# Adding the experts' weighted rows by index to a sum in DRAM, in place of gathering them per token

**Profiler page.** One profiled execution on the slowest core, in us unless ns is written; L12 is line 12 of the kernel. 1 busy time (PEld: TensorE's weight loads), 2 busy tenths in 40 slices (PEclk: granted clock), 3 DMA queues, 4 the chain that ended last, 5 costly groups with the idle time before them and its releaser, 6 DMA issues. The chain is left out here.

```text
span 2714.0 us, 45226 instructions
## 1 busy us (share of the span) xinstructions
PE 2240.5 (83%) x15785; PEld 1258.2 (46%) x15785; DVE 1892.7 (70%) x5810; ACT 1507.3 (56%) x3172; POOL 348.9 (13%) x349
## 2 busy tenths in 40 slices
PE   5766299999999999999999999999576129999930
PEld 2433144444444444444444444444265028999920
DVE  4432298998899989999899989997055426666632
ACT  2333047787777777787778877877401014444410
POOL 0000000101101101110000000000042550000044
PEclk9888579999899989999899989998887559999965
DMA  4776860431432343244143233111152034434349
GB/s 133 241 225 222 188 195 10 81 64 31 67 65 43 55 73 48 42 73 72 18 80 64 34 64 65 18 18 15 31 163 75 22 120 138 136 128 135 103 90 112
DMA packets 176607, 241.34 MB, mean 89 GB/s; under 512 B 22628, under 2 KB 138030, under 8 KB 167072
## 3 DMA queue, kind: packets, MB, share of 16 engines
q1 hardware_dynamic: 166816, 212.11, 33.4%
q0 software_dynamic: 9600, 26.80, 4.9%
HBM read 151.02 MB, written 92.80 MB: 90 GB/s over the span
## 5 line engine op out<-in xcount | busy, mean ns | idle before, releaser
L632 ACT ACTIVATE probs<-s_banks 128x512 f32<-128x512 f32 (+3 forms) x2560 | 1184.5, 538 | 350.7 <-PE s_banks L585 192.2
L669 DVE TENSOR_REDUCE rowmax<-m_banks 128x1 f32<-128x512 f32 x1536 | 966.1, 683 | 107.2 <-PE m_banks L596 100.3
L596 PE MATMUL m_banks<-ks,qs 48*128 48x512 f32 (+3 forms) x2560 | 825.3, 444 | 70.3 <-DMA vs<-v_scratch 64.4
L585 PE MATMUL s_banks<-qs,ks 50*128 50x512 f32 (+3 forms) x2560 | 859.5, 434 | 19.0 <-ACT probs L632 11.4
L612 PE MATMUL v_bank<-probs,vs 128*32 128x512 f32 (+3 forms) x5120 | 633.4, 568 | 0.4 <-ACT probs L632 0.4
L585 PEld LDWEIGHTS s_banks<-qs,ks 50*128 50x128 f32 x2560 | 417.9, 192 | 400.1 <-ACT probs L632 364.9
L596 PEld LDWEIGHTS m_banks<-ks,qs 48*128 48x128 f32 x2560 | 412.4, 195 | 338.9 <-DVE rowmax L669 135.2
L666 DVE CUSTOM_DVE_ANT_0 unused<-m_banks,c_maskq 128x128 bf16<-128x128 f32 (+3 forms) x1024 | 464.6, 486 | 72.2 <-issue 69.1
L1257 PE MATMUL e_banks<-w_parts,hid_parts 128*128 128x256 f32 x1536 | 188.8, 284 | 1.1 <-DVE hid_parts L1176 1.1
L1257 PEld LDWEIGHTS e_banks<-w_parts,hid_parts 128*128 128x128 f32 x1536 | 185.4, 192 | 1.7 <-DVE hid_parts L1176 1.7
L1242 PE MATMUL e_banks<-xinT,w_parts 128*128 128x512 f32 x768 | 179.3, 393 | 5.1 <-DVE w_parts L1155 5.1
(11 more groups left out here) (166 smaller groups left out, 1551.6 us busy)
## 6 DMA issues: line engine op xcount, KB each, us to landing
w<-in_L_ffn_fc_w SPq DMA_DIRECT2D x32, 1024.0 KB, 5.1
q_scratch<-parts SPq DMA_DIRECT2D x64, 256.0 KB
k_scratch<-parts SPq DMA_DIRECT2D x64, 256.0 KB
v_scratch<-vt SPq DMA_DIRECT2D x64, 256.0 KB, 4.1
qs<-q_scratch SPq DMA_DIRECT2D x32, 512.0 KB, 11.9
ks<-k_scratch SPq DMA_DIRECT2D x32, 512.0 KB, 14.0
vs<-v_scratch SPq DMA_DIRECT2D x32, 512.0 KB, 21.4
qs<-q_scratch SPq DMA_DIRECT2D x32, 256.0 KB, 12.1
```

The lines of the kernel that those rows point to most:

```text
L585: ins = pe.matmul(bank, ks[rows, slot, h // 2, k * P:(k + 1) * P], qs[rows, slot, h // 2, q * CH + first:(q + 1) * CH], start=True, stop=n ...
L596: pe.matmul(room(("M", NM * group + n))[:, 0:width], qs[rows, slot, h // 2, t * P:(t + 1) * P], ks[rows, slot, h // 2, c * CH:c * CH + wid ...
L632: act.activation(probs[:, n % PR, 0:width], s_banks[:, (NS * group + n) % SRING, 0:width], ACT.Exp, scale=SCALE).then_inc(p_ready, 1)
L669: dve.tensor_reduce(out, scores, AX.X, ALU.max).then_inc(m_used, 1)
```

**Timings so far.**

| what | us |
|---|---|
| median of 3 runs | 2706.0 |
| lowest and highest | 2705.56, 2712.88 |
| the profiled execution's own time | 2715.6 |
| its span | 2714.0 |

**Reference program.**

```python
xt = layer_norm(hidden, ln2_w, ln2_b).reshape(T, D)
logits = xt @ router_w
probs = jax.nn.softmax(logits, axis=-1)
...
m1 = m1 * (loc1 < C)
m2 = m2 * (loc2 < C)
g1 = (probs * m1).sum(-1)
g2 = (probs * m2).sum(-1)
denom = jnp.maximum(g1 + g2, jnp.finfo(jnp.float32).eps)
g1, g2 = (g1 / denom, g2 / denom)
...
dispatch = d1 + d2
combine = g1[:, None, None] * d1 + g2[:, None, None] * d2
xin = jnp.einsum('tec,td->ecd', dispatch, xt)
h = jax.nn.gelu(jnp.einsum('ecd,edf->ecf', xin, fc1_w) + fc1_b[:, None, :], approximate=False)
eout = jnp.einsum('ecf,efd->ecd', h, fc2_w) + fc2_b[:, None, :]
eout = eout * (1.0 - MOE_TOKEN_DROPOUT)
moe_out = jnp.einsum('tec,ecd->td', combine, eout).reshape(b, s, D)
return resid + moe_out
```

**Change tried.** A row of `xin_scratch` becomes 264 values wide: behind the 256 of the token stand its number and the number of its row of gates. Rows that nothing is scattered to name a spare row behind the sum (16 fills in stage b write these, in place of 8). Stage d stores `base` to `sum_scratch` in DRAM, and the gates of all tokens and experts to `gates_scratch`. In stage e, GpSimd gathers the 16 gates of each of the expert's 512 rows by index (4 transfers), multiplies the expert's output by them (4 products), and adds the rows by index to `sum_scratch` with 4 indirect transfers that accumulate; these wait until those of the expert before have landed. The store to `eout_scratch` is gone. Stage f is a copy of `sum_scratch` to the output.

```diff
+ROW = D + 8
+TOKEN, GATES = D, D + 1
+SPARE = CAP
...
+            empty = rden[:, 0:CAP // P * ROW].rearrange("p (j r) -> p j r", r=ROW)
+            pool.iota(empty[:, :, TOKEN].bitcast(I32), [[P, CAP // P]], base=T, channel_multiplier=1).then_inc(rden_set, 1)
+            pool.wait_ge(rden_set, 2)
...
-            fill = xin_dram.rearrange("(f p r) d -> f p (r d)", f=FILLS, p=P)
-            for n in range(FILLS):
-                pool.dma_start(fill[n], rden[:, :]).then_inc(filled, 16)
+            slots = xin_dram.rearrange("(e j p) d -> e p j d", e=E, p=P)
+            for e in range(E):
+                pool.dma_start(slots[e], empty).then_inc(filled, 16)
...
+        @block.sync
+        def _(sp):
+            tiles = sum_dram[0:T, :].rearrange("(t p) d -> p t d", p=P)
+            for n in range(4):
+                cut = slice(n * NTILE // 4, (n + 1) * NTILE // 4)
+                sp.dma_start(tiles[:, cut], base[:, cut, :]).then_inc(base_stored, 16)
+            sp.wait_ge(gates_ready, 1)
+            sp.dma_start(gates_dram.rearrange("(p t) e -> p (t e)", p=P),
+                         all_gates[:, :, :].rearrange("p t e -> p (t e)")).then_inc(gates_stored, 16)
+            sp.wait_ge(base_stored, 16 * 4)
+            sp.wait_ge(gates_stored, 16)
...
+            pool.iota(xt[:, :, TOKEN].bitcast(I32), [[P, NTILE]], base=0, channel_multiplier=1).then_inc(named, 1)
+            pool.iota(xt[:, :, GATES].bitcast(I32), [[1, NTILE]], base=0, channel_multiplier=NTILE).then_inc(named, 1)
+            pool.memset(xt[:, :, GATES + 1:ROW], 0.0).then_inc(named, 1)
+            pool.wait_ge(named, 3)
...
-            settle(dve.tensor_tensor(gates[:, :, :], gates[:, :, :], one[:, :].unsqueeze(1).to_broadcast([P, 2, NTILE]), ALU.mult))
+            settle(dve.tensor_tensor(work[:, :, :], kept[0][:, :, :], kept[1][:, :, :], ALU.add))
+            settle(dve.tensor_tensor(work[:, :, :], work[:, :, :], probs[:, :, :], ALU.mult))
+            dve.tensor_tensor(all_gates[:, :, :], work[:, :, :], wide(one[:, :]), ALU.mult).then_inc(gates_ready, 1)
...
-            with pool.Fori(0, E // 2) as i:
-                for u in range(2):
-                    e = i * 2 + u
-                    pool.wait_ge(added, e * 2 + 4)
-                    dst = eout_dram[bass.ds(e * CAP, CAP), :].rearrange("(j p) d -> p j d", p=P)
-                    pool.dma_start(dst, eout[:, u]).then_inc(stored[u], 16)
+            for e in range(E):
+                i, u = e // 2, e % 2
+                pool.wait_ge(named, e + 1)
+                for j in range(CAP // P):
+                    pool.indirect_dma_start(out=gate_rows[:, u, j, :], out_offset=None, in_=gates_dram,
+                                            in_offset=bass.IndirectOffsetOnAxis(ap=names[:, e, j, 1:2], axis=0)).then_inc(gated[u], 16)
+                pool.wait_ge(gated[u], TURN * (i + 1))
+                pool.wait_ge(added, e * 2 + 4)
+                for j in range(CAP // P):
+                    pool.tensor_scalar(scaled[:, u, j, :], eout[:, u, j, :], gate_rows[:, u, j, e:e + 1], None,
+                                       ALU.mult).then_inc(weighed, 1)
+                pool.wait_ge(weighed, (e + 3) * (CAP // P))
+                if e > 0:
+                    pool.wait_ge(summed[1 - u], TURN * (i + u))
+                for j in range(CAP // P):
+                    pool.indirect_dma_start(out=sum_dram, out_offset=bass.IndirectOffsetOnAxis(ap=names[:, e, j, 0:1], axis=0),
+                                            in_=scaled[:, u, j, :], in_offset=None, compute_op=ALU.add).then_inc(summed[u], 16)
             for u in range(2):
-                pool.wait_ge(stored[u], 16 * E // 2)
+                pool.wait_ge(summed[u], TURN * (E // 2))
...
+                dve.wait_ge(rows_in[u % 2], i * 16 + 16 * (1 + u // 2))
+                dve.tensor_copy(names[:, bass.ds(e, 1)], xin[:, u % 2, :, TOKEN:GATES + 1].bitcast(U32).unsqueeze(1)).then_inc(named, 1)
...
-                dve.wait_ge(stored[u], i * 16)
+                dve.wait_ge(weighed, e * (CAP // P) + CAP // P)
...
-        @block.gpsimd
-        def _(pool):
-            for t in range(NTILE):
-                if t >= RING:
-                    pool.wait_ge(total_ready, t - RING + 1)
-                for n in range(2):
-                    pool.indirect_dma_start(out=rows[:, t % RING, n, :], out_offset=None, in_=eout_dram,
-                                            in_offset=bass.IndirectOffsetOnAxis(ap=gather_row[:, n, t:t + 1], axis=0))\
-                        .then_inc(gathered[t % RING], 16)
-
-        @block.vector
-        def _(dve):
-            for t in range(NTILE):
-                r = t % RING
-                dve.wait_ge(gathered[r], 32 * (t // RING + 1))
-                dve.scalar_tensor_tensor(out=half[:, r, :], in0=rows[:, r, 0, :], scalar=gates[:, 0, t:t + 1],
-                                         in1=base[:, t, :], op0=ALU.mult, op1=ALU.add).then_inc(half_ready, 1)
-                dve.wait_ge(half_ready, t + 1)
-                if t >= RING:
-                    dve.wait_ge(stored[r], 16 * (t // RING))
-                dve.scalar_tensor_tensor(out=total[:, r, :], in0=rows[:, r, 1, :], scalar=gates[:, 1, t:t + 1],
-                                         in1=half[:, r, :], op0=ALU.mult, op1=ALU.add).then_inc(total_ready, 1)
+        dst = out.rearrange("b s d -> (b s d)").rearrange("(n p w) -> n p w", n=PIECES, p=P)
+        src = sum_dram[0:T, :].rearrange("t d -> (t d)").rearrange("(n p w) -> n p w", n=PIECES, p=P)
...
-            for t in range(NTILE):
-                sp.wait_ge(total_ready, t + 1)
-                sp.dma_start(out_tiles[t], total[:, t % RING, :]).then_inc(stored[t % RING], 16)
-            for r in range(RING):
-                sp.wait_ge(stored[r], 16 * (NTILE // RING))
+            for n in range(PIECES):
+                sp.dma_start(dst[n], src[n]).then_inc(stored, 16)
+            sp.wait_ge(stored, 16 * PIECES)
...
-    xin_dram = nc.dram_tensor("xin_scratch", [E * CAP, D], F32).ap()
-    eout_dram = nc.dram_tensor("eout_scratch", [E * CAP, D], F32).ap()
+    xin_dram = nc.dram_tensor("xin_scratch", [E * CAP, ROW], F32).ap()
+    gates_dram = nc.dram_tensor("gates_scratch", [T, E], F32).ap()
+    sum_dram = nc.dram_tensor("sum_scratch", [T + SPARE, D], F32).ap()
```

More of the change, by code:

```diff
@@ L22 @@
 U32 = mybir.dt.uint32
+I32 = mybir.dt.int32
 P = 128
@@ L381, in stage_b @@
     ONES = 16 * SLOTS * 2 * PARTS
-    FILLS = E * CAP * D // P // S
     FFN = B * HG
@@ L483, in spread @@
                 else:
-                    sp.wait_ge(filled, 16 * FILLS)
+                    sp.wait_ge(filled, 16 * E)
                 for h in range(GH):
@@ L760, in _ @@
                     pool.wait_ge(xt_ready, c + 1)
-                    pool.tensor_copy(xt[:, bass.ds(i * (2 * TPC) + u * TPC, TPC), :], xt_now[:, u]).then_inc(xt_kept, 1)
+                    pool.tensor_copy(xt[:, bass.ds(i * (2 * TPC) + u * TPC, TPC), 0:D], xt_now[:, u]).then_inc(xt_kept, 1)
         @block.vector
@@ L890, in stage_d @@
 def stage_d(nc, scratch, const, keep):
-    xin_dram, = scratch
-    xt, logits, gates, gather_row = keep
+    xin_dram, gates_dram, sum_dram = scratch
+    xt, base, logits = keep
     with ExitStack() as ctx:
@@ L916, in stage_d @@
         one, two, denom = sb("d_one", flat), sb("d_two", flat), sb("denom", flat)
+        gates, all_gates = sb("gates", [P, 2, NTILE]), sb("all_gates", cube)
         scatter_row = [sb(f"scatter_row{n}", flat, U32) for n in range(2)]
@@ L924, in stage_d @@
         ids_ready = sem("ids_ready")
+        named = sem("named")
         masks_ready = sem("masks_ready")
@@ L928, in stage_d @@
         scattered = sem("scattered")
+        gates_ready = sem("gates_ready")
+        gates_stored = sem("gates_stored")
+        base_stored = sem("base_stored")
         block = ctx.enter_context(nc.Block())
@@ L1026, in find_rows @@
                 dve.wait_ge(rows_ready, n + 1)
-                settle(dve.tensor_tensor(two[:, :], one[:, :], any_kept[n][:, :], ALU.mult))
-                settle(dve.tensor_copy(gather_row[:, n, :], two[:, :]))
             for n in range(2):
@@ L1039, in _ @@
             settle(dve.reciprocal(one[:, :], denom[:, :]))
-            settle(dve.tensor_tensor(gates[:, :, :], gates[:, :, :], one[:, :].unsqueeze(1).to_broadcast([P, 2, NTILE]), ALU.mult))
+            settle(dve.tensor_tensor(work[:, :, :], kept[0][:, :, :], kept[1][:, :, :], ALU.add))
+            settle(dve.tensor_tensor(work[:, :, :], work[:, :, :], probs[:, :, :], ALU.mult))
+            dve.tensor_tensor(all_gates[:, :, :], work[:, :, :], wide(one[:, :]), ALU.mult).then_inc(gates_ready, 1)
 def stage_e(nc, weights, scratch, const):
     fc1_w, fc2_w, fc2_b = weights
-    xin_dram, eout_dram = scratch
+    xin_dram, gates_dram, sum_dram = scratch
     FB = F // P
@@ L1054, in stage_e @@
     HRING = 4
+    TURN = 16 * (CAP // P)
     HI, LO = 0, 1
@@ L1067, in stage_e @@
```

(52 more changed lines are left out.)

**Forecast.** TensorE was taken to set the pace through the experts, and gathers the 114.4 us tail. Replacing that tail with 50 us saves 64; with 5 us charged for stores, fills and names, net 60: 2646 us, range 2622 to 2692.

**Outcome.** New time over old: 0.9703, so faster.

| | before | after |
|---|---|---|
| median, us | 2710.46 (10 runs, 2697.59 to 2722.95) | 2632.98 (10 runs, 2619.18 to 2644.42) |
| ratio | | 0.9703, 95% interval 0.9676 to 0.9731 |
| span of the profiled execution, us | 2714.0 | 2619.8 |

The medians are 77.5 us apart; the ratio of 0.9703 stands for 80 us, with 73 to 88 as its interval. The two profiled spans are 94.2 us apart. Three marks that both programs have split this: the first GpSimd instruction of stage d, the end of the last scatter, and the end of the last `eout` of stage e.

A forecast was written before the change was run, and what follows sets the result against it.

The forecast's parts named there:

- The tail: From the last expert's output to the kernel's end: 114.4 us before, 50 us forecast after, so 64 less.
- the final copy: Last stage: 4.2 MB copied, counted as 8.4 MB read and written at 302 GB/s, about 28 us, plus 2 of start.
- The landing of the adds and the change of stage: After the last expert's adds: landing estimated at 9 us (1.05 MB read and written at 116 GB/s), 3 to close the stage.
- Products and adds: After the last expert's output, on GpSimd: four products of 256 elements, 2.8 us, and four indirect adds, 5 us.
- the store of the base rows, the finer fills and the copies of names: Added work outside the tail, mostly hidden under the choice of experts and attention: charged 5 us in all.
- 116 GB/s: Rate of the DMA engines late in the old last stage's gathers, at 0.97 busy; used to size the adds' landing.
- 18 us per expert in a period near 23: GpSimd's added work per expert: gate gathers 5, their landing 5, products 2.8, adds 5; hidden behind TensorE, delaying nobody.
- The way to the other side: Adding DMAs, each waiting for the one before, make an expert take 30 us, not 23: 112 us cost, about 2759; slower 0.09.

**Why the prediction was right, and where its sizes were off.**

- **The forecast and its direction.** 2646 us were forecast with a range of 2622 to 2692, and 2632.98 us were measured (ratio 0.9703, 0.9676 to 0.9731). The main cause of the gain is that the experts' rows reach the sum while TensorE works on the next expert, and that no stage of indirect transfers stands behind the last matmul. The stretch from the last expert's output to the end fell from 114.4 to 33.6 us. The choice of experts with the scatters took 1.0 us more (111.0), and the experts took 397.2 us as before. A test of this: with the adds of only eight of the sixteen experts moved behind the last matmul, the same transfers and bytes, that last stretch was 100.7 us and the kernel took 2710.45 us, against 2712.53 for the kernel before on the same chip. With all adds left out it was 24.5 us and the experts took 397.4 us, so here the adds that run under the matmuls cost the path nothing.
- **The tail, said to be 64 us shorter, was 80.8 us shorter.** The term that was mis-sized most is the final copy: 28 and 2 us were counted, by taking its 4.2 MB twice (read and written) at the 302 GB/s of a stretch before the experts. The profile showed 15.8 us and 265 GB/s: a DRAM-to-DRAM copy's bytes stand once in that column (265 GB/s times 15.84 us is 4.2 MB). Counted once, the same sum gives 14 and 2 us. The landing of the adds and the change of stage took 6.1 us where 9 and 3 were counted; the 9 was worked out from the 116 GB/s of the gathers, a rate that came from their indices (see below). Products and adds took more than counted, 3.6 us (2.8) and 7.2 us (5).
- **5 us were charged for the store of the base rows, the finer fills and the copies of names; 1.0 us is seen, in stage d, the choice of experts and the scatters.** The store ran before the scatters: the DMA engines moved 299 GB/s in the 14 us behind the stage's start, and next to nothing (1 GB/s) from then to the first scatter. The scatters themselves, 64 in a row, took 83.3 us in place of 82.5, with rows of 264 values in place of 256 and the 256 KB of the gates stored beside them; which of these makes the 0.8 us stays open. The copies of the names do not show: the experts took 397.2 us before and after. The fills lie before stage d, in a stretch that varied by 47 us between the profiled kernels (last table), so these profiles show no price for them. From the start of stage d to the end the gain is 80.8 - 1.0 = 79.8 us, where 60 were forecast, from a median before that is 2710.46 with ten runs where it was 2706.0 with three.
- **The last stage before had the DMA engines at 0.97 for only 116 GB/s. That came from the indices.** The prediction took this rate for gathers as such. Only about 1,600 of 8,192 choices found room, by the bytes that were scattered (18.41 MB of the software queue less 16.78 of gathers and stores, at 1024 bytes a row), and all the others gathered row 0. With a row of its own for each in the kernel before, the stage took 86.0 us from the first gather in place of 107.8, and the gathers landed in 2.7 us in place of 9.2. So 21.8 of the 80.8 us were lost to that row before, and 59.0 us are what leaving the stage out brought.
- **GpSimd was said to need 18 us per expert in a period near 23. That was wrong, and that nothing came of it is luck.** By GpSimd's groups in the profile after, over 16 experts and with the idle time inside them, the terms measured 5.6 us for the gate gathers ((70.0 + 19.4) / 16; 5 counted), 3.5 of waiting for their landing (49.4 / 14, at the 14 experts that waited for it; 5 counted), 6.0 for the products (95.5 / 16; 2.8 counted) and 8.0 for the adds ((109.5 + 19.1) / 16; 5 counted): 23.1 us, as long as the period of 23.3. The products were sized as a 16th of one instruction of 4096 elements, 0.70 us; a product of 256 takes 0.91 us when VectorE rests (3.63 us for the last expert's four) and 1.50 us on average over all experts. The "SBUF — State Buffer" page of the Trainium skill (section "Who interferes with whom") says that GpSimd shares a port pair with VectorE, and that a VectorE instruction with two inputs in SBUF contends with a GpSimd instruction that reads SBUF. Such instructions of VectorE ran beside the products, and the 0.91 and 1.50 us agree with it; no run here takes them away, so this cause is not shown by a test. An add takes GpSimd 1.71 us to issue, where a gather took 0.96. Computing the products twice showed how little room there was: 3.2 us more per expert gave a GpSimd period of 25.75 us, and the kernel took 2673.2 us.
- **The way to the other side, adds that take so long that an expert needs 30 us, did not come.** An add has landed 4.0 us after its issue (median), and GpSimd never once waited for those of the expert before. That wait is in the kernel for its result: the page "DMA: Bandwidth & Descriptors" of the Trainium skill (section "Rules for kernel authors") says that an accumulating transfer reads its destination and writes it later, and that another write in between is lost. No run here shows this. With half of the adds behind the last matmul, where nothing hides it, the wait cost 2.3 us for each expert.

The profiled execution after reached stage d 14.4 us earlier than the one before. This is put down to TensorE's clock and not to the change: the kernel before with other indices reached it 29.1 us earlier than the kernel before. Stage d is the one that chooses the experts. Over seven profiled executions of seven kernels, whose attention is the same but for the fills, that mark lies between 2063.3 and 2110.6 us, in the order of the clock granted to TensorE from 500 to 2000 us of the span (1.00 is 2.4 GHz and 0.50 is 1.2; these are means over the stretch, in which TensorE was busy 1437 to 1449 of 1500 us in all seven):

| kernel | granted clock | stage d begins, us |
|---|---|---|
| before, dropped choices gather rows of their own | 0.96 | 2063.3 |
| after | 0.95 | 2078.1 |
| after, empty slots name gates of their own | 0.95 | 2081.5 |
| before | 0.94 | 2092.4 |
| after, without adds | 0.94 | 2092.7 |
| after, half of the adds late | 0.93 | 2106.7 |
| after, products twice | 0.92 | 2110.6 |

The windows view of the kernel before and of the kernel after for that stretch:

```profile
500.00:2000.00 1500.00, 1442.40 (x11413) 667.11 (x11410) 1263.96 (x4221) 1122.71 (x2480) 151.78 (x146) 0.94 0.31 52
```

```profile
500.00:2000.00 1500.00, 1442.81 (x11448) 674.44 (x11440) 1265.34 (x4224) 1119.62 (x2478) 156.80 (x148) 0.95 0.31 53
```

Runs of one and the same kernel show it too: of 19 runs of the kernel before on one chip, the longest span (2725.1 us) had the lowest clock over the whole span, 0.878, and the shortest (2689.9 us) one of the highest, 0.892. The 47 us between the profiled kernels are more than half of the change's effect. A comparison of two spans alone would have put 94 us down to the change; the stretches from stage d on and the ratio of the runs both say 80.

**What to carry to other kernels.**

Indirect transfers cost their issue on GpSimd, here 1.3 to 2 us for 128 rows, and in a stage of their own that issue is most of the stage's time (64 gathers at 1.26 us in 86.0 us); under matmuls it cost nothing here. That holds as long as GpSimd's whole chain per turn, waits included, stays below the period of the engine that sets the pace. Count that chain from durations measured beside a busy VectorE, not from an instruction that ran alone. And look at what the indices are: empty or dropped entries that all name row 0 made a stage of gathers 21.8 us longer, and an index of their own cost a few small instructions, which do not show in stage d (110.2 us against 110.0).

**What was not expected of the hardware.**

- Gathers of 1 KB rows that mostly read one row of DRAM held the DMA engines at 0.97 for 116 GB/s and landed in up to 12.2 us; with distinct rows, most of them one behind the other, gathers of the same 8.39 MB landed in 2.7 us each, at 0.47 of the engines and 146 GB/s. A plain store beside them was slowed too, 8.7 us against 1.9. Of rows of 64 bytes a gather landed in 5.0 us against 3.6. What in the memory does this no run here shows.
- Issuing an indirect transfer that adds takes GpSimd 1.54 us with nothing beside it, a gather or a scatter of rows of about 1 KB 0.95 to 0.97.
- A copy of 4.2 MB from DRAM to DRAM in eight transfers took 15.8 us with its start and landing, 265 GB/s; the best stretch of loads into SBUF that was read before the change had 302.
